# The delta rule's read transposed, its norm's scale moved behind the output projection, and a new order of steps

## The chip, the cores and the metric

The kernel runs on one core of one Trainium2 chip. The metric is the device time of one execution in microseconds (us), lower is better. Before the change it is 2331.67 us, the median of three runs (2329.76 to 2333.71).

## The reference, cut to what matters

A decoder layer for a batch of 32 sequences of 128 tokens with 256 features: a gated delta rule with a mixture of experts behind it, a cross-attention, and a layer of routed columns, each with a residual and a layer norm. The change lies in the delta rule:

```python
x = zrms(hidden_states, w_ln1)
q, k, v, z = split(x @ W_qkvz)               # q, k: 4 heads of 128; v, z: 8 heads of 128
beta, g = sigmoid(b), -exp(A_log) * softplus(a + dt_bias)
q, k, v = split(silu(causal_dwconv(concat(q, k, v), conv_w)))   # then q, k normalized
def step(S, (qt, kt, vt, gt, bt)):           # the delta rule, token by token
    S = S * exp(gt)
    delta = (vt - kt @ S) * bt
    S = S + outer(kt, delta)
    return S, qt @ S
core = core * rsqrt(mean(core * core) + EPS) * gate_norm_w      # per token and head
core = core * silu(z)
h = resid + core.reshape(B, S, 8 * 128) @ W_out
x = zrms(h, w_ln2)                           # then 8 experts, 2 of them chosen per token
out = h + moe(x)
# x = layernorm(x + out); cross-attention (16 heads of 16) on it; then 16 columns, one chosen
```

## The kernel before, in words

One batch element at a time passes through three stages: a (norm, projections, convolution, delta rule), b (output projection, experts, and the queries, keys and values of the cross-attention) and c (the attention, the columns, the output). Tokens and features are both 128 wide, so a tile is 128x128; everything is f32 but a few masks. The stages of different elements overlap: in one trip of the loop every engine issues the steps of stage a for one element, of stage b for the element before and of stage c for the one before that.

Each engine has a queue of its own and takes its instructions strictly in the order written. That order is the table ORDER: per engine a list of step names; a name with @1, @2 or @3 is done that many trips later than the element's first step. Engines wait for each other by counting semaphores (`pe.wait_ge(*u_ok(n, 1))`).

The delta rule is solved for a whole sequence of 128 tokens at once. Steps that the prediction speaks of, with the lines of before:

- a_kk and a_qk (L515, L522) form the products of keys with keys and with queries; a_dec0 and a_dec1 (L507, L508) the decay between two tokens. On VectorE a_lower (L1027 into kkT) and a_score (L1027 into scoreT) multiply them.
- a_init (L1046 to L1057) and the levels a_laKH and a_lbKH (level K = 0 to 3, half H = 0 or 1 of the heads) invert the triangular 32x32 blocks: on TensorE two products of 32x32 blocks a level (L532, L542), behind each a small step on VectorE (L1065; L1070 and L1072) that the next product waits for. a_pa and a_pb (L550, L558) join blocks of 32 to 64, with a copy on VectorE between them (L1076).
- a_vT0 and a_vT1 (L497) transpose the values, a_u0 and a_u1 (L1023) scale them into u.
- a_mt (L564) forms the coupling of the upper to the lower 64 tokens, a_w0 and a_w1 (L572 solve_w, L1081) apply it to u; a_sz (L581) and a_o (L589) are the read.
- a_core0 and a_core1 (L1087) scale the read by its norm and multiply it with the gate z (a_z0, a_z1, L470); the norm's scale comes from squares summed on ScalarE (L877) and four small steps on GpSimd per half.
- b_oT (L597 core_T, L883) transposes core; b_w (L605) projects it, all eight heads summed in one bank of PSUM; b_hid (L1094) adds the residual into hmid. b_sum, b_rs, b_x2 and b_x2T follow: the norm of hmid and its transpose, which the experts read (b_router, b_gu0 to b_gu3, b_dn0, b_dn1).
- Of stage c: c_s (L683) the scores, c_max (L1158) and c_exp (L923) their maxima and exponentials, c_pT (L690) transposes of these; c_c0, c_c1 (L736) the columns, c_wT (L746) a small transpose of the choice, c_pj (L759) their projection, c_sum3 and c_y3 (L1236 to L1245) the sum and the norms behind it.

Of the kernel before, what the change touches and what calls it, by code (L numbers as in the profile page):

```python
# [105 lines left out]
def first(n):  # L106
# [5 lines left out]
    pe="a_la10@1 a_la11@1 b_router@2 b_gu0@2 b_gu1@2 a_lb10@1 b_gu2@2 b_gu3@2 a_lb11@1 a_la20@1 b_dn0@2 "  # L112
# [4 lines left out]
       "a_lb00 a_lb01 b_x2T".split(),  # L117
    act="b_oT0@2 b_oT1@2 a_mix2@1 b_sum@2 b_cT@2 b_x2T@2 b_sg0@2 b_rl@2 b_rt@2 b_sg1@2 a_sum a_mix3@1 b_y1T@2 "
       "a_zf@1 b_q@2 a_zo@1 c_exp0 a_mt@1 c_exp1 c_exp2 a_xT c_exp3 a_sz0@1 c_pT0 a_ba c_pT1 a_sz1@1 a_qkv0 "
       "a_o0@1 c_R a_qkv1 a_o1@1 a_ln a_mix0 a_z0 a_seg a_z1 c_y2T a_mix1 a_qkv2 c_h a_sq c_lt a_qkv3 c_c0 "  # L120
       "c_wT a_st c_c1 c_te a_dec0 a_dec1".split(),
    dve="a_lb01@1 b_v@2 a_la10@1 a_conv31@1 a_conv32@1 c_y4@3 b_top@2 a_la11@1 a_lb10@1 a_score@1 b_act0@2 "
# [1399 lines left out]
```

## Time and profile before

| | us | share of the span |
|---|---|---|
| median of three runs | 2331.67 | |
| the profiled execution | 2329.89 | |
| its span, first to last instruction | 2327.9 | |
| TensorE matmuls (PE) busy | 2219.2 | 95% |
| TensorE weight loads (PEld) busy | 1901.7 | 82% |
| VectorE (DVE) busy | 1678.1 | 72% |
| ScalarE (ACT) busy | 1404.4 | 60% |
| GpSimd (POOL) busy | 768.9 | 33% |

Busy is time in which the engine had an instruction running; what an engine waits for is not in it. The shares are means over the whole span, with a ramp of some 77 us at the start and a drain at the end. The mean granted clock of TensorE is 0.984 of full speed, 2.4 GHz.

### The profile page before, as it was taken

Reading aid. Unit: us, or ns where it says so; the run is one execution under the profiler, and the core shown is the slowest. Engines: PE = TensorE matmul, PEld = TensorE weight load, DVE = VectorE, ACT = ScalarE, POOL = GpSimd, SP = SyncE. Lnnn points to the kernel's source line nnn. Section 1 sums busy time; section 2 is a strip of 40 time slices with the busy share of each in tenths; the row PEclk is TensorE's granted clock in tenths of the full one; section 3 lists DMA queues with packets and bytes.
Section 4 is the critical chain, followed back from the end, with each engine's and each line's share of the span. In section 5 each row is a group of like instructions: output and inputs, shape, how many; then the busy total and the mean of one; then the engine's idle time right before and its main releaser. Section 6 shows DMA issues by size and latency. Waiting matters only on the chain.

```text
span 2327.9 us, 82936 instructions
## 1 busy us (share of the span) xinstructions
PE 2219.2 (95%) x33994; PEld 1901.7 (82%) x34026; DVE 1678.1 (72%) x5322; ACT 1404.4 (60%) x4326; POOL 768.9 (33%) x1771
## 2 busy tenths in 40 slices
PE   5899999999999999999999999999999999999986
PEld 4788888888888888888888888888888888888875
DVE  4577777777777777777777777777777777777753
ACT  3576555776555776555776555776555776555742
POOL 2332324333324332324332324333323333324321
PEclk8899999999999999999999999999999999999997
DMA  6000000000000000000000000000000000000000
GB/s 221 7 2 10 9 10 9 9 2 10 10 9 9 9 2 9 10 9 9 9 2 9 10 10 9 9 2 10 9 10 9 9 2 9 10 9 9 7 4 3
DMA packets 25065, 30.75 MB, mean 13 GB/s; under 512 B 8529, under 2 KB 21857, under 8 KB 23921
## 3 DMA queue, kind: packets, MB, share of 16 engines
q1 hardware_dynamic: 24688, 25.46, 3.3%
q8 instruction: 270, 4.42, 0.8%
q14 instruction: 107, 0.87, 0.1%
HBM read 21.25 MB, written 4.19 MB: 11 GB/s over the span
## 4 chain that ended last, share of the span: by engine, by line
PE 55%; DVE 22%; ACT 18%; issue 4%; POOL 1%; DVEq 0%; POOLq 0%
PE bank_b L644 10%; PE bank_a L460 6%; PE bank_b L736 5%; PE bank_b L652 5%; DVE acc L1010 4%; PE bank_a L542 4%; DVE diag L1046 3%; PE bank_b L673 3%; DVE y1p L1140 3%; DVE u L1087 3%; PE bank_a L581 3%; PE bank_a L572 3%; ACT prob L923 2%; ACT acc L814 2%; PE bank_a L532 2%
## 5 line engine op out<-in xcount | busy, mean ns | idle before, releaser
L1010 DVE SCALAR_TENSOR_TENSOR acc<-ypad,convw,acc 128x128 f32<-128x128 f32 x1536 | 432.2, 349 | 73.0 <-ACT acc L814 72.7
L460 PEld LDWEIGHTS bank_a<-xnT,wqkvz 128*128 128x128 f32 x2048 | 242.6, 195 | 43.3 <-DVE u L1087 42.8
L460 PE MATMUL bank_a<-xnT,wqkvz 128*128 128x128 f32 x2048 | 258.9, 281 | 17.1 <-DVE u L1087 17.1
L911 ACT ACTIVATE y1T<-bank_b 128x256 f32<-128x256 f32 x32 | 12.3, 384 | 313.0 <-PE bank_b L666 313.0
L1417 POOL TENSOR_SCALAR lnv<-mv 128x1 f32<-128x1 f32 x128 | 31.1, 243 | 509.5 <-DVE mv L1101 506.9
L923 ACT ACTIVATE prob<-bank_b,nmax 128x128 f32<-128x128 f32 x512 | 179.7, 374 | 2.2 <-DVE nmax L1160 1.8
L814 ACT ACTIVATE acc<-bank_a,convw 128x128 f32<-128x128 f32 x512 | 149.4, 405 | 0.0
L1321 POOL TENSOR_TENSOR gate<-ba,dtb 128x8 f32<-128x8 f32 x32 | 6.5, 203 | 430.3 <-ACT ba L825 430.3
L1158 DVE TENSOR_REDUCE smax<-bank_b 128x4 f32<-128x512 f32 x128 | 87.8, 686 | 68.5 <-PE bank_b L683 68.5
L736 PEld LDWEIGHTS bank_b<-y2T,wc 128*128 128x128 f32 x1024 | 124.3, 195 | 14.4 <-issue 14.4
L903 ACT ACTIVATE prob<-bank_b 128x512 f32<-128x512 f32 x64 | 38.2, 597 | 160.1 <-PE bank_b L644 160.1
L542 PEld LDWEIGHTS bank_a<-ablk,xblk 32*32 32x32 f32 x8192 | 88.8, 107 | 55.2 <-issue 47.6
L644 PE MATMUL bank_b<-x2T,wg 128*128 128x128 f32 x1024 | 131.9, 282 | 0.0
L736 PE MATMUL bank_b<-y2T,wc 128*128 128x128 f32 x1024 | 130.0, 281 | 0.0
L532 PE MATMUL bank_a<-zblk,kkT 32*32 32x32 f32 x8192 | 114.1, 195 | 14.2 <-DVE zblk L1054 5.6
L652 PE MATMUL bank_b<-wd,prob 128*128 128x256 f32 x512 | 127.2, 392 | 0.0
L532 PEld LDWEIGHTS bank_a<-zblk,kkT 32*32 32x32 f32 x8192 | 93.8, 107 | 38.1 <-issue 33.4
L644 PE MATMUL bank_b<-x2T,wu 128*128 128x128 f32 x1024 | 124.8, 275 | 0.0
L759 PE MATMUL bank_b<-wp,prob 128*128 128x256 f32 x512 | 121.1, 380 | 1.1 <-DVE prob L1230 1.1
L644 PEld LDWEIGHTS bank_b<-x2T,wg 128*128 128x128 f32 x1024 | 120.7, 194 | 1.3
L1140 DVE SCALAR_TENSOR_TENSOR y1p<-bank_b,route,y1p 128x256 f32<-128x256 f32 x224 | 107.1, 478 | 20.2
L542 PE MATMUL bank_a<-ablk,xblk 32*32 32x32 f32 x8192 | 112.8, 195 | 8.1 <-issue 6.1
(244 smaller groups left out, 5845.3 us busy)
## 6 DMA issues: line engine op xcount, KB each, us to landing
xin<-in_x_dram SPq DMA_DIRECT2D x32, 128.0 KB, 2.1
cin<-in_ctx_dram SPq DMA_DIRECT2D x32, 128.0 KB, 2.1
out_dram<-yout SPq DMA_DIRECT2D x32, 128.0 KB, 2.9
wqkvz<-in_wqkvz_dram SPq DMA_DIRECT2D x6, 512.0 KB, 6.8
...
```

The source lines that it names most:

```text
L460: last = mm(A[bank][:, b * P:(b + 1) * P], wqkvz[:, c, o:o + P], xnT[:, c, :], start=(c == 0), stop=(c == KC - 1))
L532: last = mm(A_LEVEL[half][r, BLK * h:BLK * (h + 1)], kkT[r, h, r], zblk[r, h, :], start=True, stop=True)
L542: last = mm(A_LEVEL[half][r, BLK * h:BLK * (h + 1)], xblk[r, h, :], ablk[r, h, :], start=True, stop=True)
L644: last = mm(Bk[bank][:, b * P:(b + 1) * P], w[:, c, o:o + P], x2T[:, c, :], start=(c == 0), stop=(c == KC - 1))
L652: mm(Bk[DOWN[e]][:, D * (b % 2):D * (b % 2) + D], act_[:, e, :], wd[:, e, :], start=True, stop=True)\
L736: last = mm(Bk[2 + half][:, b * P:(b + 1) * P], wc[:, c, o:o + P], y2T[:, c, :], start=(c == 0), stop=(c == KC - 1))
L759: last = mm(Bk[2][:, 0:D], gcw[:, b, :], wp[:, b, :], start=(b == 0), stop=(b == 7))
L814: fn(acc[:, c, :], A[bank][:, b * P:(b + 1) * P], ACT.Copy, scale=convw[:, c, TAPS - 1:TAPS])\
L923: last = fn(prob[:, j, b, :], Bk[j][:, b * P:(b + 1) * P], ACT.Exp, scale=HD ** -0.5, bias=nmax[:, 4 * j + b:4 * j + b + 1], accum_out=esu ...
L1010: stt(acc[:, c, :], ypad[:, c, k:k + P], convw[:, c, k:k + 1], acc[:, c, :], ALU.mult, ALU.add).then_inc(conv.sem, 1)
L1140: stt(y1p[:, :], Bk[DOWN[e]][:, D * (b % 2):D * (b % 2) + D], route[:, e:e + 1], y1p[:, :] if e else xh[:, :], ALU.mult, ALU.add).then_inc ...
L1158: nc.vector.tensor_reduce(smax[:, 4 * b:4 * b + 4], quad(Bk[b]), AX_X, ALU.max).then_inc(smax_ok.sem, 1)
```

## The change

The read of the delta rule is formed transposed (features on partitions, tokens along a row): the gate z is formed transposed too, so core needs no transposes ahead of the projection. a_w falls away: a_mt now forms two products of 64x64 blocks per head, one of which completes the inverse and one of which completes the scores, so that the read uses u as it is. a_low copies the second into scoreT. The norm's scale is no longer applied to core: the squares are summed over features by a matmul with ones (a_os) and turned back by two transposes (a_ot), the scale is formed for all heads in three GpSimd steps (a_osc), and it is applied behind the projection, where each head has its own part of a bank and VectorE scales and adds the eight parts (b_hid0, b_hid1). The table ORDER is new on all engines.

```diff
-    pe="a_la10@1 a_la11@1 b_router@2 b_gu0@2 ... b_oT0 c_pj1 b_oT1 b_w0 b_w1 a_la00 a_la01 b_cT a_qk b_v "
+    pe="b_gu2@2 a_lb11@1 a_la20@1 ... c_pj0 c_pj1 a_qk b_w0 a_la00 b_w1 "
+       "a_la01 b_cT a_lb00 a_lb01 a_la10 a_vT0 b_v b_x2T a_lb10 a_la11 b_router b_gu0 b_gu1".split(),
...
+        HEAD = (1, 1, 3, 3, 2, 2, 0, 0)
...
             def zgate(n, half):
-                for c in range(KC):
-                    o = CONV_DIM + 512 * half
-                    last = mm(A[(0, 3)[half]][:, :], xnT[:, c, :], wqkvz[:, c, o:o + 512],
-                              start=(c == 0), stop=(c == KC - 1))
+                for b in range(4):
+                    o = CONV_DIM + (4 * half + b) * P
+                    for c in range(KC):
+                        last = mm(A[(0, 3)[half]][:, b * P:(b + 1) * P], wqkvz[:, c, o:o + P], xnT[:, c, :],
+                                  start=(c == 0), stop=(c == KC - 1))
...
             def a_mt(n):
+                pe.wait_ge(*score_ok(n))
                 pe.wait_ge(*zfull_ok(n)).then_inc(pe_passed.sem, 1)
                 for h in range(HV):
-                    last = mm(A[0][TOP, 64 * h:64 * h + 64], zfull[TOP, h, TOP], kkT[TOP, h, BOT], start=True, stop=True)
+                    part = slice(64 * h, 64 * h + 64)
+                    mm(A[0][BOT, part], kkT[TOP, h, BOT], zfull[TOP, h, TOP], start=True, stop=True)
+                    last = mm(A[3][BOT, part], zfull[BOT, h, BOT], scoreT[BOT, h, BOT], start=True, stop=True)
...
             def read(n, half):
-                    last = mm(A[1 + half][:, b * P:(b + 1) * P], szT[:, h, :], u[:, h, :], start=True, stop=True)
+                    last = mm(A[1 + half][:, b * P:(b + 1) * P], u[:, h, :], scoreT[:, h, :], start=True, stop=True)
+            def a_os(n):
+                pe.wait_ge(*o_sq(n, 2))
+                pe.wait_ge(*core_ok(n, 1))
+                for q in range(4):
+                    last = mm(A[1][32 * q:32 * q + 32, 0:2 * P], ones[:, :], junk_o[:, 2 * q:2 * q + 2, :], start=True, stop=True)
+            def a_ot(n):
+                for e in range(2):
+                    last = tr(A[1][:, (2 + e) * P:(3 + e) * P], ssT[:, e, :], ident)
...
             def project(n, half):
                 for h in range(4 * half, 4 * half + 4):
-                    last = mm(Bk[3][:, 0:D], coreT[:, h, :], wout[:, h, :], start=(h == 0), stop=(h == HV - 1))
+                    last = mm(Bk[HEAD[h]][:, D * (h % 2):D * (h % 2) + D], core[:, h, :], wout[:, h, :], start=True, stop=True)
...
             def b_cT(n):
+                pe.wait_ge(*h_ok(n, 2))
...
             def core_(n, half):
-                    last = stt(core[:, h, :], A[1 + half][:, (h % 4) * P:(h % 4 + 1) * P], ostat[:, OSC, h:h + 1],
-                               zs[:, h, :], ALU.mult, ALU.mult)
+                dve.wait_ge(*o_sq(n, 1 + half))
+                tt(heads(core, half), quad(A[1 + half]), heads(zs, half), ALU.mult).then_inc(core_ok.sem, 1)
+            def scaled(n, half):
+                dve.wait_ge(*o_scale(n))
+                dve.wait_ge(*x_res(n))
                 for h in range(4 * half, 4 * half + 4):
+                    dve.wait_ge(*out_ps(n, 1 + h // 2))
+                    if h:
+                        dve.wait_ge(*h_ok(n, h))
+                    stt(hmid[:, :], Bk[HEAD[h]][:, D * (h % 2):D * (h % 2) + D], ostat[:, OSC, h:h + 1],
+                        hmid[:, :] if h else xres[:, :], ALU.mult, ALU.add).then_inc(h_ok.sem, 1)
```

What the new order does on VectorE where the projection comes in. Before, from a_init's last transposes on; bank_b is the projection's bank, acc the convolution (a_conv30):

```order
352 L1057 STREAM_TRANSPOSE xblk<-zblk 128x128 x2
353 L1236 SCALAR_TENSOR_TENSOR y3p<-bank_b,lsm,y2pb 128x256
354 L1099 BN_STATS bn<-y3p 128x6
355 L1101 BN_AGGR mv<-bn 128x2
356 L1010 SCALAR_TENSOR_TENSOR acc<-ypad,convw,acc 128x128 x4
357 L1094 TENSOR_TENSOR hmid<-xres,bank_b 128x256
358 L1065 TENSOR_TENSOR ablk<-bank_a,const 128x128
359 L1105 TENSOR_SCALAR y<-y3p,mv,lnv 128x256
```

The same place after; the two rows L1068 are a_la00 and a_la01, L1073 and L1075 are a_lb00:

```order
488 L1060 STREAM_TRANSPOSE xblk<-zblk 128x128 x2
489 L1247 SCALAR_TENSOR_TENSOR y3p<-bank_b,lsm,y2pb 128x256
490 L1110 BN_STATS bn<-y3p 128x6
491 L1112 BN_AGGR mv<-bn 128x2
492 L1104 SCALAR_TENSOR_TENSOR hmid<-bank_b,ostat,xres 128x256
493 L1104 SCALAR_TENSOR_TENSOR hmid<-bank_b,ostat,hmid 128x256 x3
494 L1068 TENSOR_TENSOR ablk<-bank_a,const 128x128
495 L1104 SCALAR_TENSOR_TENSOR hmid<-bank_b,ostat,hmid 128x256 x4
496 L1068 TENSOR_TENSOR ablk<-bank_a,const 128x128
497 L1073 TENSOR_TENSOR zblk<-zblk,bank_a 128x128
498 L1075 STREAM_TRANSPOSE xblk<-zblk 128x128
```

One sum became eight, four ahead of each half of the first level; the convolution step moved behind.

On TensorE the same stretch before, from the last projection of the columns (L759) to the transpose of x2 (L626):

```order
251 L759 MATMUL bank_b<-wp,prob 128x256 x4
252 L597 MATMUL bank_b<-const,u 128x128 x4
253 L605 MATMUL bank_b<-wout,prob 128x256 x8
254 L532 MATMUL bank_a<-zblk,kkT 32x32 x32
255 L612 MATMUL bank_b<-const,cin 128x128 x2
256 L522 MATMUL bank_a<-mixed 128x128 x4
257 L620 MATMUL bank_b<-wv,cT 128x256 x2
258 L542 MATMUL bank_a<-ablk,xblk 32x32 x32
259 L626 MATMUL bank_b<-const,x 128x128 x2
```

And after (L531 is the first product of a level, L541 the second, L496 the transposes of values):

```order
237 L760 MATMUL bank_b<-wp,prob 128x256 x8
238 L521 MATMUL bank_a<-mixed 128x128 x4
239 L607 MATMUL bank_b<-wout,u 128x256 x4
240 L531 MATMUL bank_a<-zblk,kkT 32x32 x16
241 L607 MATMUL bank_b<-wout,u 128x256 x4
242 L531 MATMUL bank_a<-zblk,kkT 32x32 x16
243 L615 MATMUL bank_b<-const,cin 128x128 x2
244 L541 MATMUL bank_a<-ablk,xblk 32x32 x32
245 L531 MATMUL bank_a<-zblk,kkT 32x32 x16
246 L496 MATMUL bank_a<-const,mixed 128x128 x4
247 L621 MATMUL bank_b<-wv,cT 128x256 x2
248 L627 MATMUL bank_b<-const,x 128x128 x2
```

The projection is split around the first half level, a_qk moved ahead of it, and half a level and a_vT0 moved in ahead of b_v.

The third place is TensorE behind the last level. Before there stood, in this order, b_q (L673), a_pa (L550), a_vT1 (L497), a_pb (L558), c_s, a_mt, a_sz (L581), c_pT0 (L690). After (L549 is a_pa, L557 a_pb, L684 c_s, then a_mt's pairs):

```order
181 L667 MATMUL bank_b<-const,y 128x128 x2
182 L541 MATMUL bank_a<-ablk,xblk 32x32 x16
183 L674 MATMUL bank_b<-y1T,wq 128x128 x8
184 L549 MATMUL bank_a<-zblk,kkT 32x32 x16
185 L557 MATMUL bank_a<-ablk,xblk 32x32 x16
186 L684 MATMUL bank_b<-kT,qT 128x128 x16
187 L565 MATMUL bank_a<-zfull,kkT 64x64
188 L566 MATMUL bank_a<-scoreT,zfull 64x64
```

a_pb follows a_pa directly, and a_vT1 stands behind a_mt, with c_pT0 next.

## Rows read from the trace of the kernel before

**Rows 1.** Stage windows: stretch, length, busy PE, PEld, DVE, ACT, POOL, clock, DMA.

```profile
1473.99:1543.52 69.53, 68.21 (x1063) 58.61 (x1063) 52.25 (x167) 43.64 (x136) 23.82 (x56) 1.00 0.03 8
```

**Rows 2.** Timeline of PE, one period: start, length, line, what, idle before it.

```profile
1485.66 0.27 PE L746 MATMUL bank_b<-const,onehot 128*16 128x128 f32 x1
1485.86 0.64 PE L484 MATMUL bank_a<-scoreT,ones 128*32 128x256 f32 x8
...
1488.39 1.02 PE L508 MATMUL bank_a<-gseg,const 128*128 128x512 f32 x2
...
1490.97 0.60 PE L597 MATMUL bank_b<-const,u 128*128 128x128 f32 x4
1491.41 1.89 PE L759 MATMUL bank_b<-wp,prob 128*128 128x256 f32 x8
...
1497.13 0.75 PE L532 MATMUL bank_a<-zblk,kkT 32*32 32x32 f32 x64
...
1498.08 1.06 PE L522 MATMUL bank_a<-mixed 128*128 128x128 f32 x8
1499.39 1.13 PE L620 MATMUL bank_b<-wv,cT 128*128 128x256 f32 x4 [0.25 <-ACT cT L887]
...
1501.44 0.44 PE L626 MATMUL bank_b<-const,x 128*128 128x128 f32 x2
...
1520.36 0.44 PE L666 MATMUL bank_b<-const,y 128*128 128x128 f32 x2 [0.19 <-DVE y L1105]
...
1524.02 0.66 PE L497 MATMUL bank_a<-const,mixed 128*128 128x128 f32 x4
...
1525.33 1.17 PE L683 MATMUL bank_b<-kT,qT 32*128 32x128 f32 x32
1526.43 1.14 PE L564 MATMUL bank_a<-kkT,zfull 64*64 64x64 f32 x16
...
1529.92 1.96 PE L572 MATMUL bank_a<-u,gseg 64*64 64x128 f32 x16
...
1541.53 3.60 PE L470 MATMUL bank_a<-wqkvz,xnT 128*128 128x512 f32 x8
1545.62 0.60 PE L460 MATMUL bank_a<-xnT,wqkvz 128*128 128x128 f32 x3 [0.49 <-DVE u L1087]
```

**Rows 3.** Costliest groups of the page: busy us, mean ns; idle before, releaser.

```profile
L460 PE MATMUL bank_a<-xnT,wqkvz 128*128 128x128 f32 x2048 | 258.9, 281 | 17.1 <-DVE u L1087 17.1
```

**Rows 4.** Timeline of ACT, the same period.

```profile
1485.97 0.27 ACT L967 ACTIVATE wT<-bank_b 16x128 bf16<-16x128 f32 x1
...
1486.85 1.14 ACT L953 ACTIVATE prob<-bank_b,bc 128x128 f32<-128x128 f32 x4
...
1488.20 1.28 ACT L851 ACT_TABLE_LOAD   x1
...
1528.90 0.59 ACT L868 ACTIVATE gseg<-bank_a 64x512 f32<-64x512 f32 x1
```

**Rows 5.** Timeline of DVE, the same period.

```profile
1490.68 1.23 DVE L1027 TENSOR_TENSOR kkT<-bank_a,decay 128x1024 f32<-128x1024 f32 x1 [0.52 <-ACT decay L851]
...
1497.05 1.14 DVE L1010 SCALAR_TENSOR_TENSOR acc<-ypad,convw,acc 128x128 f32<-128x128 f32 x4
1498.11 0.41 DVE L1094 TENSOR_TENSOR hmid<-xres,bank_b 128x256 f32<-128x256 f32 x1
1498.44 0.28 DVE L1065 TENSOR_TENSOR ablk<-bank_a,const 128x128 f32<-128x128 f32 x1
...
1515.82 2.21 DVE L1140 SCALAR_TENSOR_TENSOR y1p<-bank_b,route,y1p 128x256 f32<-128x256 f32 x4
...
1524.13 0.43 DVE L1076 COPY ablk<-bank_a 128x256 f32<-128x256 f32 x1 [0.71 <-PE bank_a L550]
```

**Rows 6.** Timeline of PE in the ramp, behind the first element's gate.

```profile
84.97 5.47 PE L460 MATMUL bank_a<-xnT,wqkvz 128*128 128x128 f32 x32 [2.30 <-DVE u L1087]
```

**Rows 7.** Stage windows, two microseconds of that stretch.

```profile
86.00:88.00 2.00, 2.00 (x11) 2.00 (x11) 1.27 (x4) 1.79 (x5) 1.10 (x2) 0.50 0.03 8
```

More of the change, by code:

```diff
@@ L111 @@
 ORDER = dict(
-    pe="a_la10@1 a_la11@1 b_router@2 b_gu0@2 b_gu1@2 a_lb10@1 b_gu2@2 b_gu3@2 a_lb11@1 a_la20@1 b_dn0@2 "
[4 rows of a table removed]
[L117 to L122, printed above, removed]
[4 rows of a table removed]
-       "a_conv30 b_hid a_la00 c_y3 a_la01 b_x2 a_lb00".split(),
-    pool="b_mask@2 b_rs@2 c_ln3@3 b_xh@2 b_rd@2 a_xr@1 b_rt@2 b_ln0@2 b_y1b@2 a_x a_ga a_osc0@1 a_osc1@1 c_ln1 "
-       "a_g c_rx c_sig a_sc c_y2b c_ln2 a_rq".split(),
+    pe="b_gu2@2 a_lb11@1 a_la20@1 b_gu3@2 b_dn0@2 a_la21@1 a_lb20@1 b_dn1@2 a_la30@1 a_lb21@1 b_k@2 a_lb30@1 "
[3 rows of a table added]
+       "a_la01 b_cT a_lb00 a_lb01 a_la10 a_vT0 b_v b_x2T a_lb10 a_la11 b_router b_gu0 b_gu1".split(),
+    act="b_sum@2 b_x2T@2 b_rl@2 b_sg0@2 a_sum b_rt@2 a_mix3@1 b_sg1@2 b_y1T@2 a_zf@1 b_q@2 a_zo@1 c_exp0 "
+       "a_mt@1 c_exp1 a_xT c_exp2 c_exp3 a_ba a_sz0@1 a_qkv0 c_pT0 c_pT1 a_o0@1 a_sz1@1 c_R a_qkv1 a_o1@1 "
+       "a_ln a_z0 a_os@1 a_mix0 a_seg c_y2T a_mix1 a_z1 c_h a_sq a_qkv2 a_st c_lt a_qkv3 c_c0 c_te c_wT c_c1 "
+       "a_dec0 a_dec1 a_mix2 b_cT".split(),
+    dve="b_ys0@2 a_la21@1 a_lb20@1 b_ys1@2 a_la30@1 a_lb21@1 b_y1@2 a_la31@1 c_y4@3 a_lb30@1 a_lb31@1 b_k@2 "
[4 rows of a table added]
+       "a_conv32 a_lb11 a_la20 b_act1".split(),
+    pool="c_y2b@3 c_ln2@3 b_rs@2 b_rd@2 b_xh@2 a_xr@1 c_ln3@3 a_x b_rt@2 b_ln0@2 a_ga a_rq@1 b_y1b@2 c_ln1 a_g "
+       "c_rx b_mask c_sig a_sc a_osc@1".split(),
 )
@@ L590, in read @@
                 last.then_inc(o_ps.sem, 1)
[L592 to L601 removed]
+            def a_os(n):
[3 more added lines that the diff above has]
+                    last = mm(A[1][32 * q:32 * q + 32, 0:2 * P], ones[:, :], junk_o[:, 2 * q:2 * q + 2, :], start=True, stop=True)
+                last.then_inc(os_ps.sem, 1)
@@ L776, in before_b @@
                 pe.wait_ge(w_b.sem, W_B)
-            steps = dict(a_xT=a_xT, a_ba=a_ba, a_ss=a_ss, a_st=a_st, a_kk=a_kk, a_qk=a_qk, a_pa=a_pa, a_pb=a_pb, a_mt=a_mt, b_cT=b_cT, b_v=b_v, b_x2T=b_x2T,
+            steps = dict(a_xT=a_xT, a_ba=a_ba, a_ss=a_ss, a_st=a_st, a_kk=a_kk, a_qk=a_qk, a_pa=a_pa, a_pb=a_pb, a_mt=a_mt, a_os=a_os, a_ot=a_ot, b_cT=b_cT, b_v=b_v, b_x2T=b_x2T,
                          b_router=b_router, b_k=b_k, b_y1T=b_y1T, b_q=b_q, c_s=c_s, c_R=c_R, c_pv=c_pv, c_xo=c_xo, c_y2T=c_y2T, c_h=c_h,
                          c_lg=c_lg, c_wT=c_wT, c_spread=c_spread)
-            for name, f in (("a_z", zgate), ("a_vT", values), ("a_dec", exponents), ("a_w", solve_w),
-                            ("a_sz", score_z), ("a_o", read), ("b_oT", core_T), ("b_w", project),
+            for name, f in (("a_z", zgate), ("a_vT", values), ("a_dec", exponents), ("a_sz", score_z), ("a_o", read), ("b_w", project),
                             ("b_dn", down), ("c_c", columns), ("c_pj", mix)):
@@ L1275, in before_b @@
                 ts(wout[:, :, :], wout[:, :, :], gnw[:, 0:1], None, ALU.mult).then_inc(wout_ok.sem, 1)
-            steps = dict(a_xn=a_xn, a_ss=a_ss, a_lower=a_lower, a_score=a_score, a_init=a_init, a_pa=a_pa, b_hid=b_hid, c_rec=c_rec, b_v=b_v,
+            steps = dict(a_xn=a_xn, a_ss=a_ss, a_lower=a_lower, a_score=a_score, a_init=a_init, a_pa=a_pa, a_low=a_low, a_om=a_om, c_rec=c_rec, b_v=b_v,
                          b_x2=b_x2, b_top=b_top, b_k=b_k, b_y1=b_y1, c_ao=c_ao, c_sum2=c_sum2,
```

133 lines of the change are left out of this document (59 added, 74 removed), and 15 rows, old and new, of tables (dve, pe).

## The prediction, made before the changed kernel ran

> **What bounds the kernel now.** I read the stage windows first, then TensorE's timeline over one period, and only then the other engines where TensorE waits. The work repeats once per batch element, and [rows 1] show one repetition in the steady middle: 69.53 us, of which TensorE (PE) is busy 68.21, at full clock. VectorE (DVE) has 52 us of work there, ScalarE 44 and GpSimd 24. So PE's queue sets the period, with 1.32 us of idle left in it. The largest piece of that idle is 0.49 us, in front of the third group of the qkv projection, which waits for the multiply of core on DVE [rows 2], their last row. Hence two questions: how many microseconds of PE work the change takes out of a period, and whether the new order still has every operand ready when PE comes to it. A wait in PE's queue now counts in full, 31 times (32 elements, 31 intervals).
>
> **PE's own work.** Removed: solve_w, 1.96 us (L572) [rows 2], and core_T, two times four transposes, 0.44 us for four from their start to the next step's (1490.97 to 1491.41), so 0.88. Added: a_os, the same shape as the sum of squares a_ss (L484, 0.64 with its tail), 0.60; a_ot, two transposes, half of 0.44, 0.22. The gate z goes from four 512-column matmuls (3.60, L470) to sixteen 128-column ones: [rows 3] give 258.9 us for 1024 such matmuls (two instructions each), 0.253 each, 4.05 in all, so +0.45. a_mt gets eight more 64x64 matmuls, on the other half of the rows and another bank: between 0, if each pair runs side by side, and 1.14, the price of the first eight. The sixteen 32-row matmuls of c_s need only 1.17 (L683), so strips of rows do run together here; I take 0.2. The read and the projection keep their count. Sum: -1.96 - 0.88 + 0.60 + 0.22 + 0.45 + 0.2 = **-1.4 us** (bounds -1.8 and -0.4).
>
> The 0.49 us wait goes too: core is now one multiply per half, which waits only for a square, and a_ot and c_y2T stand between the gate and that group: **-0.5**. ScalarE loses the eight squares with accumulator reads and the two core copies; it doesn't set the end, so I count nothing.
>
> **The new waits.** The projection's eight products are now scaled and added one by one on DVE (L1104 of the new kernel): eight instructions in a chain, in the form of the experts' sum y1p, four of which take 2.21 us (L1140) [rows 5]. DVE has room for these 4.4 us (two times 2.21) in a period; the question is where they stand.
>
> In the new order DVE runs a_lower, a_init, c_sum3, four of the chain, a_la00, the other four, a_la01. PE does a_la01, b_cT, a_lb00 and then a_lb01, which waits for that a_la01 on DVE. Both ways start at the small transpose c_wT (PE 1485.66).
> - DVE's way. ScalarE has copied wT 0.58 us later (1486.24); then come the second gelu, 1.14, and the table load, 1.28; the two exponentials of the decay follow, and a_lower starts 1.20 after the load's end (1489.48 to 1490.68) [rows 4, 5]. That is 4.20; it was 5.02 before, with two small ScalarE steps in between that the new order issues earlier. From a_lower to the end of c_sum3's statistics: 1490.68 to 1497.05, 6.37. Then 2.21 + 0.28 + 2.21 + 0.28 = 4.98, less some overlap, 4.9. Sum 15.5.
> - PE's way. From c_wT to a_qk, 1485.66 to 1498.08, are 12.42 us now. a_ss, a_st and core_T leave that stretch (-0.60 - 0.22 - 0.88); a_dec0 (L508, 1.02, and a short bf16 matmul ahead of it, 1.1 together) and a_qk (L522, 1.0) come in; a_lb00 is half of what two blocks of a level take (0.75), 0.38. Sum 13.2.
>
> So PE stands some **2.2 us** in front of a_lb01 (bounds 1.5 and 2.6: the sums carry overlaps of neighbours). Nothing behind it can go first, since PE's queue is in order: a_la10, a_vT0, b_v and b_x2T wait along.
>
> Next, b_x2T. Today it comes 2.92 us after the residual hmid is done (1498.11 + 0.41 to 1501.44) [rows 5, 2]. In the new order DVE does a_la01, a_lb00 and all of c_y3 before x2, as it does similar work now, while PE has four steps worth 0.38 + 0.38 + 0.66 + 1.1 (two half levels, a_vT0 as L497, b_v as L620) from 0.28 after hmid: 2.8. I take 2.9 + 0.3 - 2.8 = **0.4** (0 to 0.7).
>
> Three smaller waits come from the order alone:
> - a_pb now stands right behind a_pa. Between them DVE copies a bank: it starts 0.11 after a_pa's end and takes 0.43 (L1076) [rows 5]; a_vT1 (0.66) used to fill this. **0.55.**
> - c_pT0 needs the first four exponentials, which end 2.47 us after the scores (1526.43 to 1528.90, the start of the next ScalarE step) [rows 4]. PE used to have a_mt and both a_sz in between; now a_mt (1.3) and a_vT1 (0.66). **0.5**; a dearer a_mt would be hidden here up to that much.
> - b_y1T already waited 0.19 for the normalization (L666) [rows 2]; a_vT0 (0.66) has left that stretch and one half level (0.4) has come in, and behind b_y1T one half level is left as cover of ScalarE's copy instead of two. **0.35.**
>
> Sum of the new waits: 2.2 + 0.4 + 0.55 + 0.5 + 0.35 = 4.0. Per period: -1.4 - 0.5 + 4.0 = **+2.1 us**, times 31 = +65.
>
> A rule of the Trainium skill would make the chain cheaper: "VectorE: DVE Perf Modes", section "Side-by-side: where the cycles go for N=2048 bf16", puts an instruction at its elements plus some 158 cycles at 0.96 GHz, which for 256 columns is an estimate of 0.43 us. By it eight cost 3.45, the wait shrinks by 1.0, and 31 periods by 30 us. The trace has 2.21 for four of this form that wait for each other, 0.55 each, and that decides.
>
> **The clock.** [Rows 6 and 7] show what a gap of this size did early in this run: PE stood 2.30 us, and the 32 instructions behind it took 5.47 us instead of 4.05 (twice 16 at [rows 3]'s 0.253 a matmul), with a granted clock of 0.50, 1.2 GHz, from 86 to 88 us. A fall costs 1.4 us. The new gap of 2.2 us is about as long, in a denser neighbourhood. I let it fall in somewhat under half of the periods: +0.6 each, +19.
>
> Sum against the profiled execution, which took 2329.89 (its span is 2327.9): 2329.9 + 65 + 19 = 2414. That execution is 1.8 below the median 2331.67, so the forecast is **2416 us**. The ramp and the drain I leave as they are: the chain adds up to 3 us at the end, the removed steps take off as much.
>
> **Rivals.**
> 1. Faster: the chain is hidden. If DVE reaches the first sum early enough that only its last two additions follow the projection, the waits for a_lb01 and b_x2T vanish and the period changes by 2.1 - 2.6 = -0.5: 2331.7 - 16 = 2316 us. For it speaks DVE's 25% idle time. Against it speaks that DVE is at work without a gap from a_lower on in my sum, and that its start there hangs on ScalarE's table load, not on DVE. It decides for a gain once a_lower starts some 2.1 us earlier against c_wT than in my sum.
> 2. The clock falls in every period: 2.1 + 1.4 = 3.5, times 31 = 108: 2440 us. The Trainium skill ("TensorE: Matmul & The Clock Gate", "HAM oscillation — how this bites in real kernels") tells of kernels that pay such a fall in each turn of a loop; the one above agrees in kind, and no steady period before has a gap to show how often.
> 3. The change doesn't save what it says: the 64x64 matmuls of a_mt run one after another (+0.94, of which c_pT0's wait hides 0.5) on top of my forecast: 2416 + 14 = 2430 us.
> 4. Slips that cancel: gain and waits within 0.2%, about what a measurement of this kernel can tell from no change.
>
> **Chances.** Forecast 0.62, with its own range 2385 to 2440 (the gap without any fall of the clock is 2397; the bounds of the wait are worth -22 and +12). Rival 1: 0.14. Rival 2: 0.14. Rival 3: 0.06. Rival 4: 0.04. Faster is rival 1 alone, 0.14; the same 0.04; slower 0.82. The range, 2350 to 2450, leaves out rival 1 and a little above.
>
> **What would show it.** In the profile after: a period of about 71.6 to 72.5 us; PE idle in front of the second half of the first level's second product (L541) for some 2 us each, released by DVE ablk; about half a microsecond each in front of L557, of the transposes of prob and of y1; PE busy some 1.4 us less per period; slices or stages with a clock under 1.0. The 0.49 in front of the third qkv group gone. Wrong would be: no idle in front of a_lb01, a period under 69.5, or the sums L1104 not at 0.55 us apart.

## The result, and the profile after

The changed kernel is slower: median 2423.15 us (2415.21 to 2428.85) against 2331.96 for the kernel before on the same chip, 1.0396 times (95% interval 1.0373 to 1.0420). Forecast were 2416 us, in a range of 2350 to 2450. The profiled execution took 2421.06 us, its span 2419.3, 91.4 more than before; its mean granted clock is 0.963, before 0.984.

Three repetitions of the work in the stage windows, the view of [rows 1]; the columns are stretch, length, busy time (and instructions) of PE, PEld, DVE, ACT, POOL, granted clock, DMA share, GB/s.

```profile
940.37:1012.06 71.69, 66.31 (x1093) 58.20 (x1090) 55.36 (x168) 41.80 (x120) 22.41 (x50) 1.00 0.03 8
1517.75:1590.76 73.01, 67.86 (x1094) 59.30 (x1090) 55.58 (x168) 41.81 (x120) 22.25 (x50) 0.98 0.03 8
274.26:349.36 75.10, 70.35 (x1094) 61.97 (x1090) 55.90 (x168) 41.80 (x120) 22.38 (x50) 0.93 0.03 8
```

The first one is the clean case, the shortest of 30 full periods, as the one in [rows 1] is of the kernel before: at full clock PE works 66.31 us, 1.90 less than in [rows 1], but it is idle for 5.38 us instead of 1.32. So the period is 71.69 - 69.53 = 2.16 us longer. The other two add the clock: 11 of the 30 periods have 1.00, 12 have 0.98, 7 have 0.93 to 0.95. The mean over the 30 is 73.05, 1.36 above the clean one. The kernel before has full clock in all 30, and its mean of 69.84 is 0.31 above its own 69.53; the 11 at full clock here average 72.01, 0.32 above the clean one. So the clock costs 73.05 - 72.01 = 1.04 us per period, and 2.17 come without it.

Where PE stood in the clean period: its timeline, the view of [rows 2] (start, length, line, what, times; idle before it and what ended it). Each f32 product of the program is two matmul instructions in the trace, so the counts here are twice those of the order lists.

```profile
941.47 0.27 PE L565 MATMUL bank_a<-zfull,kkT 64*64 64x64 f32 x1
941.48 0.27 PE L566 MATMUL bank_a<-scoreT,zfull 64*64 64x64 f32 x1
...
942.55 0.66 PE L496 MATMUL bank_a<-const,mixed 128*128 128x128 f32 x4
944.11 0.66 PE L691 MATMUL bank_b<-const,prob 128*128 128x128 f32 x4 [0.91 <-ACT prob L924]
...
956.94 3.84 PE L469 MATMUL bank_a<-xnT,wqkvz 128*128 128x128 f32 x32
960.61 0.38 PE L595 MATMUL bank_a<-const,scoreT 128*128 128x128 f32 x2
...
961.05 1.95 PE L458 MATMUL bank_a<-xnT,wqkvz 128*128 128x128 f32 x16
...
970.29 0.27 PE L747 MATMUL bank_b<-const,onehot 128*16 128x128 f32 x1
...
982.57 0.45 PE L531 MATMUL bank_a<-zblk,kkT 32*32 32x32 f32 x32
982.95 0.44 PE L615 MATMUL bank_b<-const,cin 128*128 128x128 f32 x2
983.74 0.45 PE L541 MATMUL bank_a<-ablk,xblk 32*32 32x32 f32 x32 [0.35 <-issue]
986.12 0.45 PE L541 MATMUL bank_a<-ablk,xblk 32*32 32x32 f32 x32 [1.93 <-issue]
...
988.99 0.44 PE L627 MATMUL bank_b<-const,x 128*128 128x128 f32 x2 [0.65 <-DVE x L1128]
...
1007.23 0.44 PE L667 MATMUL bank_b<-const,y 128*128 128x128 f32 x2 [0.53 <-DVE y L1116]
...
1011.44 0.69 PE L557 MATMUL bank_a<-ablk,xblk 32*32 32x32 f32 x32 [0.62 <-DVE ablk L1079]
```

The two L541 are a_lb00 and a_lb01, 2.28 us together; "issue" means that the view names no releaser, and VectorE's timeline gives it: the operand of the second is the step L1068 that starts at 985.74, behind eight sums in a row.

```profile
974.36 1.22 DVE L1030 TENSOR_TENSOR kkT<-bank_a,decay 128x1024 f32<-128x1024 f32 x1
975.62 2.58 DVE L1049 TENSOR_TENSOR diag<-kkT,ckk 32x256 f32<-32x256 f32 x4
...
981.19 0.48 DVE L1104 SCALAR_TENSOR_TENSOR hmid<-bank_b,ostat,xres 128x256 f32<-128x256 f32 x1
981.78 1.66 DVE L1104 SCALAR_TENSOR_TENSOR hmid<-bank_b,ostat,hmid 128x256 f32<-128x256 f32 x3
983.36 0.28 DVE L1068 TENSOR_TENSOR ablk<-bank_a,const 128x128 f32<-128x128 f32 x1
983.57 2.25 DVE L1104 SCALAR_TENSOR_TENSOR hmid<-bank_b,ostat,hmid 128x256 f32<-128x256 f32 x4
985.74 0.28 DVE L1068 TENSOR_TENSOR ablk<-bank_a,const 128x128 f32<-128x128 f32 x1
...
988.48 0.45 DVE L1128 SCALAR_TENSOR_TENSOR x<-hmid,st_b,lnrow 128x256 f32<-128x256 f32 x1
```

And a period in which the clock falls behind that gap: from 321 to 329 us the granted clock is 0.50, 1.2 GHz, and the same steps take up to 1.85 times as long, the first gate multiplications (L645) 3.59 us instead of 2.03.

```profile
320.17 0.65 PE L541 MATMUL bank_a<-ablk,xblk 32*32 32x32 f32 x32 [1.93 <-issue]
320.59 0.66 PE L531 MATMUL bank_a<-zblk,kkT 32*32 32x32 f32 x32
321.18 1.11 PE L496 MATMUL bank_a<-const,mixed 128*128 128x128 f32 x4
322.08 1.91 PE L621 MATMUL bank_b<-wv,cT 128*128 128x256 f32 x4
...
326.24 3.59 PE L645 MATMUL bank_b<-x2T,wg 128*128 128x128 f32 x16
```

### The profile page after: what moved, and what is told of

Read it like the earlier page. It is cut to its first block, busy times and chain, and to the rows that moved or that the text cites. A ratio compares the mean times of both kernels' runs of the same rounds, so it can differ in the third digit from the quotient of the medians.

```text
span 2419.3 us, 84279 instructions
## 1 busy us (share of the span) xinstructions
PE 2200.4 (91%) x34826; PEld 1928.8 (80%) x34858; DVE 1781.9 (74%) x5354; ACT 1344.1 (56%) x3846; POOL 718.5 (30%) x1611
## 4 chain that ended last, share of the span: by engine, by line
PE 71%; DVE 12%; ACT 7%; issue 4%; POOL 1%; DVEq 0%; DMA 0%; POOLq 0%; SPq 0%
PE bank_b L645 10%; PE bank_a L458 9%; PE bank_b L737 5%; PE bank_a L469 5%; PE bank_b L653 4%; PE bank_b L760 3%; PE bank_b L607 3%; DVE y1p L1151 3%; PE bank_b L674 3%; PE bank_b L691 3%; PE bank_a L582 3%; ACT prob L924 2%; PE bank_a L575 2%; PE bank_a L531 2%; PE bank_a L541 2%
## 5 line engine op out<-in xcount | busy, mean ns | idle before, releaser
L1013 DVE SCALAR_TENSOR_TENSOR acc<-ypad,convw,acc 128x128 f32<-128x128 f32 x1536 | 461.9, 366 | 36.0 <-ACT acc L814 36.0
L458 PE MATMUL bank_a<-xnT,wqkvz 128*128 128x128 f32 x2048 | 253.2, 277 | 0.0
L458 PEld LDWEIGHTS bank_a<-xnT,wqkvz 128*128 128x128 f32 x2048 | 240.1, 193 | 0.0
L541 PE MATMUL bank_a<-ablk,xblk 32*32 32x32 f32 x8192 | 125.2, 198 | 83.0 <-issue 77.8
L541 PEld LDWEIGHTS bank_a<-ablk,xblk 32*32 32x32 f32 x8192 | 99.9, 110 | 114.6 <-issue 110.1
L531 PEld LDWEIGHTS bank_a<-zblk,kkT 32*32 32x32 f32 x8192 | 101.2, 111 | 51.2 <-issue 50.6
L888 ACT ACTIVATE cT<-bank_b 128x256 f32<-128x256 f32 x32 | 12.3, 384 | 233.0 <-PE bank_b L615 233.0
L645 PE MATMUL bank_b<-x2T,wg 128*128 128x128 f32 x1024 | 141.5, 297 | 0.0
L531 PE MATMUL bank_a<-zblk,kkT 32*32 32x32 f32 x8192 | 126.9, 199 | 8.4 <-DVE zblk L1057 6.2
L645 PEld LDWEIGHTS bank_b<-x2T,wg 128*128 128x128 f32 x1024 | 133.6, 211 | 0.0
L469 PEld LDWEIGHTS bank_a<-xnT,wqkvz 128*128 128x128 f32 x1024 | 116.7, 192 | 14.7 <-issue 14.7
L645 PE MATMUL bank_b<-x2T,wu 128*128 128x128 f32 x1024 | 128.4, 279 | 0.0
L607 PE MATMUL bank_b<-wout,u 128*128 128x256 f32 x512 | 125.3, 388 | 0.6
L469 PE MATMUL bank_a<-xnT,wqkvz 128*128 128x128 f32 x1024 | 122.8, 278 | 1.8 <-ACT acc L814 1.8
L1104 DVE SCALAR_TENSOR_TENSOR hmid<-bank_b,ostat,hmid 128x256 f32<-128x256 f32 x224 | 108.3, 484 | 21.7 <-DVE hmid L1104 1.4
```

The costliest lines, as they stand in the source:

```text
L458: last = mm(A[bank][:, b * P:(b + 1) * P], wqkvz[:, c, o:o + P], xnT[:, c, :], start=(c == 0), stop=(c == KC - 1))
L469: last = mm(A[(0, 3)[half]][:, b * P:(b + 1) * P], wqkvz[:, c, o:o + P], xnT[:, c, :], start=(c == 0), stop=(c == KC - 1))
L531: last = mm(A_LEVEL[half][r, BLK * h:BLK * (h + 1)], kkT[r, h, r], zblk[r, h, :], start=True, stop=True)
L541: last = mm(A_LEVEL[half][r, BLK * h:BLK * (h + 1)], xblk[r, h, :], ablk[r, h, :], start=True, stop=True)
L607: last = mm(Bk[HEAD[h]][:, D * (h % 2):D * (h % 2) + D], core[:, h, :], wout[:, h, :], start=True, stop=True)
L645: last = mm(Bk[bank][:, b * P:(b + 1) * P], w[:, c, o:o + P], x2T[:, c, :], start=(c == 0), stop=(c == KC - 1))
```

## The experiments

Ratios are to the kernel before, run beside each on the same chip, with 95% intervals. "After" is the changed kernel, from which all but two start. The diffs are cut to what matters, and lists in them are shortened.

**1. Six of the eight sums left out.** For every group of four heads only the first is added; the signals that count the sums are adapted.

```diff
-                for h in range(4 * half, 4 * half + 4):
+                for h in range(4 * half, 4 * half + 1):
```

> The kernel after, but VectorE adds only heads 0 and 4 to the residual: six of the eight scaled head sums are left out (everything else, the projection of all eight heads too, is done). Theory A, the prediction's largest term: the time came because the eight dependent sums stand in front of the solve's steps on VectorE, so that TensorE waits 1.93 us at the second pair of bank a's products and a little at the transposes of x2, and its clock falls there. Six sums of about 0.55 us gone would remove that wait and the clock falls: the period falls from about 72.9 us to 69.3 to 69.8, the time to 2310 to 2345 us, near the kernel before. Rival B: the time came from elsewhere (the four waits that the new order put into the solve, the scores' transposes, the changed banks): at most the 1 us of the sums that TensorE shows goes, the time stays above 2390 us.

Measured 2324.62 us, 0.9973 (0.9963 to 0.9983): theory A, all of the loss goes with the six sums. The windows show the clock back at 1.00:

```profile
1521.42:1591.11 69.69, 66.54 (x1094) 58.33 (x1090) 52.78 (x162) 41.58 (x120) 21.74 (x50) 1.00 0.03 8
```

The idle time of the smaller waits is left (3.15 us against 1.32), so the saved PE work is about paid back by them alone. The largest in sum but for c_pT0's is the one for x2, in front of which c_y3 stands on VectorE; the line is of the waits' totals (us, times, longest).

```profile
PE bank_b L627 <- DVE x L1128: 21.9, 31, 1.4
```

In the kernel after the same wait is 0.65 us in the clean period and 11.3 in sum, over 14 periods; in the slow period shown above, where PE comes to it later, there is none.

**2. Needless work in the gap.**

```diff
-       "a_la01 b_cT a_lb00 a_lb01 ..."
+       "a_la01 b_cT a_lb00 a_fill a_lb01 ..."
+            def a_fill(n):      # seven 128x128 products into a free bank
```

> The kernel after, with seven needless 128x128 multiplications on TensorE in the gap between the first and the second pair of bank a's solve products; nothing else is changed. Theory A: part of the time after, 0.9 to 1.0 us per period on average, is TensorE's granted clock, which falls behind this gap in some 60 in 100 periods; with work in the gap the clock stays at 1.00 in all of them, and although TensorE does about 1.6 us more per period the time goes down to 2385 to 2405 us. Rival B: the clock falls for another reason (another gap, such as the one at the probabilities' transposes), and the needless work does nothing or adds to the path: 2420 us or more.

Measured 2397.78 us, 1.0286 (1.0269 to 1.0303): theory A. More work, less time:

```profile
1135.38:1207.20 71.82, 68.29 (x1107) 59.97 (x1103) 55.46 (x168) 41.75 (x120) 22.15 (x50) 1.00 0.03 8
```

So some 25 us of the 91 are the clock, and it falls because of this gap: with it filled, 28 of 30 periods have full clock, and the mean granted clock is 0.984, that of the kernel before.

**3. The sums behind the solve.**

```diff
-  pe  a_la01 b_cT a_lb00 a_lb01 a_la10 a_vT0 b_v b_x2T a_lb10 a_la11
+  pe  a_la01 b_cT a_lb00 a_vT0 a_lb01 b_v a_la10 a_la11 a_lb10 b_x2T
-  dve c_sum3 b_hid0 a_la00 b_hid1 a_la01 a_lb00 c_y3 b_x2 a_la10 a_lb01 b_v
+  dve c_sum3 a_la00 b_hid0 a_la01 a_lb00 b_hid1 a_lb01 a_la10 a_la11 b_x2 a_lb10 b_v c_y3
```

> The kernel after with another order on TensorE and VectorE around the sums, and no work left out: VectorE does the first solve product ahead of the sums, the second group of four sums behind the first solve levels, and the shared norm's steps after the branch's (for which their intermediate gets a buffer that is free then); TensorE does the values' transposes between the solve's first products. Theory A: the sums cost what stands behind them, so with the solve's products ahead of four of them TensorE's wait of 1.93 us shrinks by about 1.5 us per period and most clock falls go: 2345 to 2370 us. Rival B: the sums take VectorE's time whatever stands behind them, and the waits only move to later products or to the transposes of x2: 2405 us or more.

Measured 2458.21 us, 1.0539 (1.0521 to 1.0557): theory A is refuted, and rival B's 2405 us or more holds: it is slower than after. PE's timeline shows why: the solve runs early, and then everything that is left needs x2, which needs the last sum.

```profile
1584.59 0.45 PE L531 MATMUL bank_a<-zblk,kkT 32*32 32x32 f32 x32 [0.77 <-DVE zblk L1073]
...
1586.39 0.69 PE L627 MATMUL bank_b<-const,x 128*128 128x128 f32 x2 [0.81 <-DVE x L1128]
1587.56 1.02 PE L633 MATMUL bank_b<-wr,x2T 128*128 128x8 f32 x4 [0.47 <-ACT x2T L896]
1588.43 3.76 PE L645 MATMUL bank_b<-x2T,wg 128*128 128x128 f32 x16
```

Three gaps stand where one stood, and the first gate multiplications behind them run at half clock (3.76 us). Periods are 73.0 to 74.9 us long, with a granted clock of 0.98 in one of 73.0 and 0.95 in one of 74.6. In this order the chain of sums couldn't be put off, as it ends in x2.

**4. GpSimd's two additions moved.** In the kernel after they run beside a_init.

```diff
-    pool="c_y2b@3 c_ln2@3 ... b_mask c_sig a_sc a_osc@1"
+    pool="c_ln2@3 ... b_mask c_sig c_y2b a_sc a_osc@1"
```

> The kernel after, with one step of GpSimd (two additions of 128x256 for the shared norm's later sums) moved from behind the output scales to ahead of the row scales; nothing else changes. In the kernel after, GpSimd's two additions run while VectorE does the four diagonal products, which took 2.74 us there, where an undisturbed one takes 0.42 us (its minimum is 0.41, its maximum 1.01). Theory A: the two engines slow each other, and these products stand ahead of the sums, so the chain to the solve becomes 0.5 to 0.6 us shorter: the products take 2.1 us or less, the time falls to 2395 to 2412 us. Rival B: the long product is VectorE's own wait or a quirk of its profile, or the delay moves to the convolution beside the additions' new place: 2415 to 2430 us.

Measured 2380.84 us, 1.0218 (1.0201 to 1.0235): theory A, and more than it said. GpSimd's timeline in the kernel after shows the two additions over the very stretch of the diagonal products (975.62 to 978.20):

```profile
975.63 1.00 POOL L1445 TENSOR_TENSOR y2pb<-y,rows 128x256 f32<-128x256 f32 x1
976.59 0.91 POOL L1445 TENSOR_TENSOR y2lb<-y,rows 128x256 f32<-128x256 f32 x1
```

The products' own view, after and then here (nanoseconds, least, median and most of the 128 instructions):

```profile
L1049 DVE TENSOR_TENSOR diag<-kkT,ckk x128: 411/422/1006, 37.4 to 2281.3; 32x256 f32<-32x256 f32 x128
```

```profile
L1049 DVE TENSOR_TENSOR diag<-kkT,ckk x128: 411/416/423, 38.3 to 2237.6; 32x256 f32<-32x256 f32 x128
```

Four take 1.70 us instead of 2.58 to 2.74 in all but three of the 32 elements, so the chain is 0.9 to 1.0 shorter: PE's wait at a_lb01 is 1.47 and that at a_lb00 gone. The clock falls less deep too (no period below 0.98), but more often, in 24 of 30.

**5. The chain regrouped.** Run 4, and the sums in four pairs directly behind the sum of stage c, its statistics and norm steps later.

```diff
+  pe   a_lb00 a_vT0 b_v a_la10 a_lb01 a_lb10 b_x2T a_la11 b_router
+  dve  c_sum3 b_hid0 a_la00 b_hid1 b_hid2 a_la01 b_hid3 a_lb00 c_st3 a_la10 b_x2 a_lb01 a_lb10 b_v c_y3
-        y3g = x2
+        y3g = y3p
```

> The kernel after with GpSimd's two additions moved as in the run before it, and another order around the sums, no work left out: VectorE's eight sums in four steps of two that begin directly behind the shared norm's sum and go on without a pause but for the solve's first two products; the shared norm's statistics behind the sums and its other steps behind x2 (their intermediate in a buffer that is free then); TensorE does the values' transposes and the value projection while the sums run, and the later solve products and x2's transposes behind them. Theory A: what binds is the chain on VectorE from the scores' lower part to x2, and it can be made some 1.2 us shorter and its wait filled: TensorE's waits around the second pair of solve products shrink to less than 0.7 us in sum, the clock holds in most periods, the period is 69.3 to 70.3 us, the time 2312 to 2348 us. Rival B, after what the reordering before showed: VectorE's eight sums move the wait to x2's transposes whatever the order, and the clock falls behind that gap instead: 2370 us or more.

Measured 2346.83 us, 1.0072 (1.0056 to 1.0088): theory A. Four fifths of the loss (74 of 91 us) came from where the sums and GpSimd's additions stood, not from the number of sums. The clock is full in 26 of 30 periods; a typical one:

```profile
1533.59:1603.61 70.02, 66.57 (x1094) 58.30 (x1089) 54.77 (x168) 41.81 (x120) 21.87 (x50) 1.00 0.03 8
```

**6. Seven sums put into the kernel before.**

```diff
                 tt(hmid[:, :], xres[:, :], Bk[3][:, 0:D], ALU.add)
+                for h in range(1, HV):
+                    dve.wait_ge(*h_ok(n, h))
+                    stt(hmid[:, :], Bk[3][:, 0:D], con("later")[:, P - 1:P], hmid[:, :], ALU.mult, ALU.add).then_inc(h_ok.sem, 1)
```

> The kernel before, where the one addition of the residual and the output projection is followed by seven more sums of the kernel after's kind on VectorE, each on the one before it, which add the projection times a column of zeros: the value stays the same and only VectorE's work changes. Theory A: these seven sums of about 0.55 us, 3.85 us in all, stand ahead of the first solve product and of x2 on VectorE, where TensorE has only some 0.2 us of slack left, and this order has nothing else to put there: the period grows by 3.3 to 4.2 us, with clock falls by up to 1.5 us more: 2430 to 2505 us, above the kernel after, whose order takes part of the sums beside the projection. Rival B: VectorE, busy about three quarters of the span, takes the sums in its idle time, and what the kernel after lost came from its order and its other waits: 2331 to 2360 us.

Measured 2500.77 us, 1.0729 (1.0707 to 1.0750): theory A, at its upper end. The chain alone, in the order of before, costs 171 us, 5.2 per period in the mean of 30 (75.06 against 69.84), with a mean granted clock of 0.948 over the span. The wait shows at b_v, not at the solve:

```profile
PE bank_b L620 <- ACT cT L887: 125.8, 32, 4.7
```

ScalarE has b_sum, which needs the last sum, ahead of b_cT in its queue, and b_v needs that copy: 3.9 us per period. The kernel after lost 91 us, 80 less. As an estimate, its 1.9 us less of PE work in 30 periods are 57 us of these; its order, which puts sums beside the projection and b_cT ahead of b_sum, would be the rest. No run takes the two apart.

**7. One wait less in the experts' stretch.** From run 5: there PE waits 0.71 us for the product of a_la11, behind convolution steps on VectorE, as its timeline there shows.

```profile
1587.61 0.42 PE L541 MATMUL bank_a<-ablk,xblk 32*32 32x32 f32 x29 [0.71 <-issue]
```

```diff
-  dve  a_lb10 b_v c_y3 b_top a_conv30 a_conv31 b_act0 a_la11 a_conv32
+  dve  a_lb10 a_la11 b_v c_y3 b_top a_conv30 b_act0 a_conv31 a_conv32
```

> The regrouped kernel with one more change of VectorE's order: the second half's first product of the next solve level (ready on TensorE since the gate's first multiplications) directly behind the first half's step, and four of the convolution's steps behind the first expert activations instead of ahead of them. In the regrouped kernel TensorE waits 0.71 us in the experts' stretch for that product, which VectorE comes to only after 2.84 us of convolution and the activation. Theory A: the regrouped kernel is bound by TensorE's work and its last few waits, so that wait goes from each period and nothing takes its place: the period falls from 70.02 to 69.3 to 69.5 us, the time to 2320 to 2332 us, as fast as the kernel before or a little faster. Rival B: the wait only moves to the down projection or to y1's transposes: 2340 to 2350 us.

Measured 2367.73 us, 1.0153 (1.0135 to 1.0171): rival B's mechanism, at a higher price than it said. PE's timeline, then VectorE's:

```profile
1902.41 0.45 PE L541 MATMUL bank_a<-ablk,xblk 32*32 32x32 f32 x32 [0.67 <-issue]
...
1903.68 0.44 PE L667 MATMUL bank_b<-const,y 128*128 128x128 f32 x2 [0.49 <-DVE y L1116]
...
1904.59 3.48 PE L674 MATMUL bank_b<-y1T,wq 128*128 128x128 f32 x16
```

```profile
1896.23 0.48 DVE L1151 SCALAR_TENSOR_TENSOR y1p<-bank_b,route,xh 128x256 f32<-128x256 f32 x1 [0.80 <-POOL route L1422]
```

The 0.71 us are gone, but PE comes 0.7 earlier to a chain that is not: VectorE idles for the router's weights from GpSimd, and the gap now stands closely ahead of two others, with the clock falling behind them (3.48 instead of 2.05); 18 of 30 periods are below full clock, 4 in run 5.

**8. GpSimd's move alone, in the kernel before.**

```diff
-       "a_g c_rx c_sig a_sc c_y2b c_ln2 a_rq"
+       "a_g c_rx c_sig c_y2b a_sc c_ln2 a_rq"
```

> The kernel before with GpSimd's two additions for the shared norm moved ahead of the row scales, where its diagonal products on VectorE took 2.15 us beside them; nothing else. Theory A: the slowing of VectorE beside GpSimd is a cost of its own, but in the kernel before only the 0.2 to 0.6 us that TensorE waits in that stretch depend on it: the products take 1.7 us, the period falls by 0.1 to 0.4 us, the time to 2318 to 2328 us. Rival B: the kernel before hides it wholly behind TensorE's other work: 2328 to 2334 us.

Measured 2321.46 us, 0.9955 (0.9940 to 0.9970): theory A. This one line in the order is the best version I found, faster than both kernels. The four products in the period of [rows 5], the view of them over this run, and a typical period of it:

```profile
1491.94 2.15 DVE L1046 TENSOR_TENSOR diag<-kkT,ckk 32x256 f32<-32x256 f32 x4
```

```profile
L1046 DVE TENSOR_TENSOR diag<-kkT,ckk x128: 411/416/496, 39.1 to 2186.4; 32x256 f32<-32x256 f32 x128
```

```profile
1384.47:1453.56 69.09, 68.09 (x1069) 58.60 (x1064) 51.78 (x166) 43.64 (x135) 23.81 (x55) 1.00 0.03 8
```

**9. The route ahead of the next input.** From run 7.

```diff
-  act  b_sg0@2 a_sum b_rt@2        pool  c_ln3@3 a_x b_rt@2
+  act  b_sg0@2 b_rt@2 a_sum        pool  c_ln3@3 b_rt@2 a_x
```

> The kernel of the run before it, with the router's weights moved ahead of the next layer input on two engines: ScalarE does the router's tanh before the squares of the next x (which wait for x's transfer), and GpSimd the route before that x's scale. In the run before, VectorE idled 0.80 us at the first weighted sum of the experts for GpSimd's route, the wait for the solve product was gone, and waits of 0.67 and 0.49 us stood behind the keys' projection instead, with the clock at half behind them in about half the periods. Theory A: that second chain (x's transfer, ScalarE's squares, the tanh, the route, the weighted sums, y1's transposes) is what took the gain away: without it both later waits shrink by 0.8 us together, most clock falls go, the period is 69.0 to 69.7 us and the time 2308 to 2332 us. Rival B: the gap before the query projection stays whatever is done ahead, or VectorE is the bound there: 2345 us or more.

Measured 2345.41 us, 1.0071 (1.0057 to 1.0086). By the time alone this is rival B's 2345 or more. The mechanism was A's: the waits of 0.67 and 0.49 are 0.18 and 0.25 in a period at full clock, and most periods are 69.4 to 69.8 us.

```profile
2018.94 0.68 PE L541 MATMUL bank_a<-ablk,xblk 32*32 32x32 f32 x29 [0.18 <-issue]
...
2020.20 0.44 PE L667 MATMUL bank_b<-const,y 128*128 128x128 f32 x2 [0.25 <-DVE y L1116]
```

The time was not A's, because ten periods take 70.8 to 72.6. Seven of these have a pause like the one in this timeline of PE:

```profile
1931.56 0.25 PE L531 MATMUL bank_a<-zblk,kkT 32*32 32x32 f32 x3 [1.09 <-issue]
...
1932.59 3.49 PE L645 MATMUL bank_b<-x2T,wg 128*128 128x128 f32 x16 [0.24 <-DVE vpad L1122]
```

PE stops for 1.09 us with three of the step's 32 matmul instructions left, where nothing in the program waits, and the clock falls behind it, as in five of the seven.

**10 and 11. The same kernel with a shifted instruction stream.** 22 and 36 needless products on PE, once, before the first element.

```diff
+            for i in range(22):      # 36 in the other
+                mm(A[1][:, 0:32], ident, const[:, 0:32], start=True, stop=True)
```

> The kernel of the run before it with 22 needless small multiplications on TensorE once, ahead of all periods; the order of the work is the same. In that run seven periods have a pause of 0.7 to 1.2 us in the middle of the 32 small products of one step (L531) in which TensorE waited for no signal, at 246.5, 876.2, 1087.7, 1299.0, 1721.3, 1931.6 and 2143.2 us, multiples of 211 us (three periods) apart, with 11, 8, 7, 6, 4, 3 and 2 products left: it moves by one product per three periods. Theory A: the pause is TensorE's supply of instructions, which the profile shows arriving in 277 packets of 16 KB, so it sits at a fixed place of the instruction stream; 22 multiplications more, with 22 weight loads, shift that place by 44 instructions out of the row of solve steps, most of the pauses and the clock falls behind them go, and the time falls to 2315 to 2336 us. Rival B: the pause comes from a wait of this order that the profile doesn't name: it stays where it is, with the same products left, and the time stays at 2341 to 2350 us.

> As the run beside it, with 36 needless multiplications, a shift of 72 instructions. Theory A: the pause's place moves the other 28 instructions on; if any stay, they have another number of products left than 11 to 2 or stand at another step, and the time differs from that of the kernel without them by more than 0.2%. Rival B: the same seven pauses at the same products, 2341 to 2350 us.

With 22: 2346.98 us, 1.0070 (1.0051 to 1.0090). The seven pauses are still there, but one period later and with 12, 11, 10, 9, 7, 4 and 3 of the 32 left: the place moved, as A says, and the time didn't fall, against A and in B's range. With 36: 2338.98 us, 1.0042 (1.0028 to 1.0056), and behind the ramp no pause at L531 is left: the 30 periods up to the last take 2092.8 us, the kernel before's 2095.3. What the run is slower by lies in the ramp (139.4 us to the first scores instead of 128.7), and that is the needless work itself: TensorE's first transposes of x come at 26.51 us instead of 13.84, behind this row.

```profile
11.13 15.57 PE L775 MATMUL bank_a<-const 128*128 128x32 f32 x72
```

So a pause belongs to a place in the stream of instructions, not to a signal, and the traces say which. Each of the seven in run 9 ends 1.28 to 1.51 us after a 16 KB packet of the instruction queue has landed; these packets come 8.4 us apart in the mean (277 in the span). And TensorE's instructions from one pause to the next (matmuls, weight loads, semaphore instructions) are 26, 52 or 78 times 256. From the pause at 1721.28 to that at 1931.56 there are 3268 matmuls, 3268 weight loads and 120 semaphore instructions, 6656 or 26 x 256:

```profile
1721.28:1931.56 210.28, 200.45 (x3268) 175.21 (x3268) 164.36 (x501) 125.61 (x360) 67.72 (x150) 1.00 0.03 8
```

So TensorE stands still there until its next 256 instructions are in. Why only some of the 277 packets bring such a pause, the traces don't say. The Trainium skill ("Runtime: NRT & Kernel Launch", "Instruction fetch mechanics") says that instructions are refilled in 16 KiB blocks of 256, and the trace agrees in both numbers. The expectation had the shift wrong, not the mechanism: the 22 products are 44 matmuls with 44 weight loads in the trace, 88 instructions and not 44. A period has 2218 of them, 170 more than a multiple of 256, and 170 + 88 is 2 above 256: the same place comes back one period later and one matmul with its weight load earlier, which is what run 10 shows. In run 7 the same pause stands in 8 of the 18 periods below full clock.

## Why the prediction was right, step by step

- **PE's work: -1.4 forecast, -1.90 measured** (68.21 to 66.31). Two terms were too dear. a_mt's 32 matmul instructions took 1.08 us, from 941.47 to the next step at 942.55, no more than its 16 took before (1.07 to the next step, 1.14 with the tail, [rows 2]): the two 64-row halves run side by side for nothing, not for 0.2. And z took 3.67 (956.94 to 960.61), not 4.05: the sum in [rows 3] counts the tail of each stretch, which the next step overlaps (L458 at 961.05 is busy 1.95, and the next step starts 1.79 later). With the tails, z went from 3.60 to 3.84, by 0.24 and not 0.45. The measured -1.90 lies just outside the bounds, -1.8 and -0.4.
- **The qkv wait: -0.5.** Right: L458 at 961.05 has none.
- **The wait at a_lb01: 2.2 forecast, 0.35 + 1.93 = 2.28 measured.** Both ways of the working held (their sums, 15.5 and 13.2, differ by 2.3). PE's took 13.55, from 970.29 to the end of a_lb00 without its wait. On VectorE's, c_wT to a_lower is 4.07 (forecast 4.20), a_lower to the first sum 6.83 (6.37), sums and two solve steps 4.83 (4.9). Of the excess of 0.46, 0.43 are the diagonal products, 2.58 instead of the 2.15 they took before; runs 4 and 8, with 1.70 in both, show that both had GpSimd in them.
- **x2's transposes: 0.65** (0.4, bound 0.7). **a_pb: 0.62** (0.55). **c_pT0: 0.91** (0.5): 0.2 of the excess is the cheap a_mt, 1.08 where the forecast had 1.3, which shows up here as waiting. **y1T: 0.53**, 0.34 more than the 0.19 before (0.35). Not in the forecast: the waits of 0.25 at b_v and 0.15 at L542 before are gone, and one of 0.18 at L541 came.
- **Sum per period: +2.1 forecast, +2.16 measured** in the clean period. Its two halves each missed by half a microsecond, in opposite directions: PE's work by -0.5, the idle time by +0.56 (4.06 more against 3.5). The agreement of the sum is partly luck.
- **The clock: +0.6 forecast, about +1.05 measured** (1.36 less the 0.31 of before). This is the term that was mis-sized, in both its factors: I let the clock fall in under half of the periods, and it fell in 19 of 30; and I took 1.4 us for a fall, where the 12 periods at 0.98 are 0.8 above the mean at full clock and the 7 at 0.93 to 0.95 are 3.1 above it. These 7 make two thirds of the cost. In 30 periods the term is 31 us against the 19 forecast; the ramp and drain, which I left as they were, gave back 5: that is the 7 us between forecast and result. Rival 2, a fall in each period, did not happen: 11 periods of 30 pass the same gap at 1.00.
- **Rival 1, the hidden chain**, needed VectorE 2.1 us earlier; run 4 shows that about half of that is to be had from GpSimd, and run 5, with a wait of 0.17 left at that pair, that order hides the rest, but the kernel as it stood had neither. **Rival 3** is refuted by the side-by-side products.
- **VectorE's price of a sum: 0.55 us apart**, as forecast (four in 2.25). That is not the 0.43 estimated by the rule of the Trainium skill that the forecast names.

What stays open: why the clock holds in 11 periods behind the same gap of 1.93 us (2.28 in two of them).
